# First attention of a two-layer kernel: a pair's sequences side by side in the probabilities, attending on 64x32 parts

**Profiler page.** The page is one execution under the profiler, slowest core; times in us unless marked ns, Lnnn a source line. Parts: engine busy times, 40 slices in busy tenths (PEclk is TensorE's granted clock), DMA queues, the critical chain, the costliest instruction groups (busy, mean ns, idle before and its releaser), DMA issues.

```text
span 886.2 us, 13659 instructions
## 1 busy us (share of the span) xinstructions
PE 853.3 (96%) x5384; PEld 716.2 (81%) x5384; DVE 668.5 (75%) x825; ACT 378.6 (43%) x829; POOL 8.5 (1%) x14
## 2 busy tenths in 40 slices
PE   7899999999999999989999999999999999997997
PEld 6899999998878788877888888888788445787996
DVE  5798887898898998798998885534454777877764
ACT  5776877678752222121221212222222112776562
POOL 1000000000000000000000000000000000000000
PEclk9999999999999999999999999999999999997999
DMA  8102111210624101010010101002736533621000
GB/s 276 43 26 67 45 47 43 67 43 20 214 88 186 36 0 36 1 36 18 18 37 1 55 0 61 1 0 106 285 119 237 200 145 143 284 97 47 1 0 24
DMA packets 26162, 69.79 MB, mean 79 GB/s; under 512 B 3200, under 2 KB 11776, under 8 KB 24064
## 3 DMA queue, kind: packets, MB, share of 16 engines
q1 hardware_dynamic: 25632, 67.53, 21.3%
q0 software_dynamic: 480, 1.57, 0.5%
HBM read 55.98 MB, written 13.11 MB: 78 GB/s over the span
## 4 chain that ended last, share of the span: by engine, by line
PE 74%; DVE 13%; ACT 6%; DMA 4%; issue 2%; SPq 1%; POOL 0%; DVEq 0%; ACTq 0%
PE PS L826 22%; PE PS L877 11%; PE PS L1121 5%; PE PS L1013 5%; PE PS L732 4%; PE PS L955 4%; PE PS L670 4%; ACT prob L1213 4%; PE PS L783 3%; PE PS L1133 2%; PE PS L1058 2%; PE PS L746 2%; PE PS L772 1%; DMA h_dram<-h_tile 1%; DVE spare L1513 1%
## 5 line engine op out<-in xcount | busy, mean ns | idle before, releaser
L826 PE MATMUL PS<-ys,wtabA 128*128 (+1 forms) x576 | 135.3, 390 | 0.8 <-DVE hf L1729 0.8
L826 PEld LDWEIGHTS PS<-ys,wtabA 128*128 128x128 f32 x576 | 107.6, 188 | 24.2 <-issue 1.3
L1300 ACT ACTIVATE sg<-PS 128x512 f32<-128x512 f32 x42 | 25.2, 599 | 187.8 <-PE PS L826 187.8
L826 PE MATMUL PS<-ys,wtabB 128*128 (+1 forms) x384 | 89.7, 389 | 0.0
L826 PEld LDWEIGHTS PS<-ys,wtabB 128*128 128x128 f32 x384 | 72.1, 188 | 15.0
L670 PE MATMUL PS<-xs,w_sb 128*128 128x256 f32 x672 | 82.3, 284 | 0.1
L670 PEld LDWEIGHTS PS<-xs,w_sb 128*128 128x128 f32 x672 | 80.9, 192 | 1.4 <-issue 1.4
L1213 ACT ACTIVATE prob<-prob,negmax 128x64 f32<-128x64 f32 x256 | 62.9, 336 | 8.7 <-DVE negmax L1657 8.6
L877 PE MATMUL PS<-hs,wtabA 128*128 128x512 f32 x272 | 66.5, 389 | 0.0
L1729 DVE TENSOR_TENSOR hf<-sg,PS 128x512 f32<-128x512 f32 x42 | 28.9, 689 | 43.7 <-PE PS L826 23.3
L877 PEld LDWEIGHTS PS<-hs,wtabA 128*128 128x128 f32 x272 | 51.1, 188 | 10.6
(11 more groups left out here) (228 smaller groups left out, 1450.6 us busy)
## 6 DMA issues: line engine op xcount, KB each, us to landing
idx_raw<-in_idx SPq DMA_DIRECT2D x22, 384.0 KB, 3.0
y_dram<-yc SPq DMA_DIRECT2D x8, 512.0 KB, 3.8
y_raw<-y_dram SPq DMA_DIRECT2D x4, 1024.0 KB, 8.3
h_dram<-h_tile SPq DMA_DIRECT2D x16, 256.0 KB, 2.0
out_rows<-out_tile SPq DMA_DIRECT2D x16, 256.0 KB, 2.1
wo_sb<-in_wo SPq DMA_DIRECT2D x1, 4096.0 KB, 13.5
wg_sb<-in_wgate SPq DMA_DIRECT2D x2, 2048.0 KB, 9.0
wu_sb<-in_wup SPq DMA_DIRECT2D x4, 1024.0 KB, 7.7
```

What stands on the lines that cost most here:

```text
L826: mm = nc.tensor.matmul(PS[:, 4 + 2 * (f % 2) + q, :], w[a][:, q * D + k * P:q * D + (k + 1) * P], ys[b][:, k, bass.ds(c * CF, CF)], start ...
```

**Old kernel.**

- time, median of 3 runs: 885.94 us (885.35 to 887.36)
- profiled execution, its time: 887.96 us
- profiled execution, its span: 886.2 us
- PE busy: 853.3 us (96% of the span)
- PEld busy: 716.2 us (81%)
- DVE busy: 668.5 us (75%)
- ACT busy: 378.6 us (43%)
- POOL busy: 8.5 us (1%)
- chain that ended last, by engine: PE 74%, DVE 13%, ACT 6%, DMA 4%

**Reference program.**

```python
q, k, v = (proj(x, W) for W in (Wq, Wk, Wv))              # (b, 16 heads, 64, 32)
q = q * minimum(attention_precision, 4.0)
scores = einsum('bhqd,bhkd->bhqk', q, k) / sqrt(32)
attn = softmax(where(causal, scores, finfo.min), axis=-1)
out = einsum('bhqk,bhkd->bhqd', attn, v)                  # then the output projection Wo
```

**Modification.** The queries on the 128 rows of `prob` were those of two sequences; now the rows are the 64 queries of one sequence for two blocks of heads (`a`), and the two sequences of a pair lie side by side in the columns (`j`). A 128x128 transpose then gives a block without zeros: keys of sequence j on rows 64j to 64j+63. Attending contracts 64 keys on a 64x32 part, 64 query columns at a time: 64 matmuls a turn instead of 32. The order of the scores' loop and where their results go change; their number and shapes do not, though each result now goes to two stretches of 64 columns. Masking on VectorE takes four instructions of 512 elements a turn instead of two of 1024, copying the transposed probabilities on ScalarE four of 128x512 instead of eight of 64x512. The two fills of `probT` with zeros go. Attending's result is announced once a turn instead of once a pair, and `beta` is held for each sequence. The diff, cut to its core:

```diff
-        prob = at("prob", o, [NP_, NH0, S], F32); o += 8192
-        probT = at("probT", o, [NP_, NH0, P], F32); o += 16384
+        prob = at("prob", o, [NP_, KD, 2, 2, S], F32); o += 8192
+        probT = at("probT", o, [NP_, NH0 // 2, P], F32); o += 16384
+        def rows_of(t):
+            return prob[:, t, :, :, :, :].rearrange("p g h j k -> p (g h j) k")
...
-            nc.gpsimd.memset(probT[:, 1, :, :], 0.0).then_inc(zeroed, 1)
...
             def scores(c):
-                for e in range(KD):
+                for half in range(KD // 2):
                     for b in range(BC):
-                        j, t = b % 2, b // 2
-                        for r in range(2):
-                            rows = slice(64 * r, 64 * r + 64)
-                            at_col = (e % 2) * 256 + t * P
-                            mm = nc.tensor.matmul(PS[64 * j:64 * j + 64, 2 * r + e // 2, at_col:at_col + P],
-                                                  qT[rows, e, b * S:(b + 1) * S], kbd[rows, e, b, :], start=True,
-                                                  stop=True, skip_group_check=True)
+                        for a in range(2):
+                            e = 2 * half + a
+                            for r in range(2):
+                                rows = slice(64 * r, 64 * r + 64)
+                                out = PS[64 * a:64 * a + 64, 2 * r + half, :].rearrange("p (h c) -> p h c", h=2)
+                                mm = nc.tensor.matmul(out[:, :, b * S:(b + 1) * S],
+                                                      qT[rows, e, b * S:(b + 1) * S], kbd[rows, e, b, :], start=True,
+                                                      stop=True, skip_group_check=True)
...
             def attend(c):
                 for t in range(NP_):
                     pe.wait_ge(pt_copied, 2 * c + t + 1)
-                    for h in range(NH0):
-                        e, r = h // 4, h // 2 % 2
-                        mm = nc.tensor.matmul(PS[32 * (h % 4):32 * (h % 4) + 32, o_bank(c) + t, e * P:(e + 1) * P],
-                                              v_sb[:, c % 2, t, h * HD0:(h + 1) * HD0], probT[:, t, 8 * r + 2 * e + h % 2, :],
-                                              start=True, stop=True, skip_group_check=True)
-                    mm.then_inc(pv_done, 1)
+                    for e in range(KD):
+                        for j in range(2):
+                            rows = slice(64 * j, 64 * j + 64)
+                            for hh in range(4):
+                                h = 4 * e + hh
+                                at_col = e * P + t * S
+                                mm = nc.tensor.matmul(PS[32 * hh:32 * hh + 32, o_bank(c) + j, at_col:at_col + S],
+                                                      v_sb[rows, c % 2, t, h * HD0:(h + 1) * HD0],
+                                                      probT[rows, t, 4 * (hh // 2) + 2 * (e // 2) + hh % 2, (e % 2) * S:(e % 2 + 1) * S],
+                                                      start=True, stop=True, skip_group_check=True)
+                mm.then_inc(pv_done, 1)
...
             def copy_prob(c):
                 for t in range(NP_):
                     act.wait_ge(pt_done, 2 * c + t + 1)
-                    for h in range(2):
-                        for j in range(2):
-                            src = PS[64 * h:64 * h + 64, 2 * t:2 * t + 2, :].rearrange("p a (m j q) -> p (a m) j q", j=2, q=S)
-                            dst = probT[64 * j:64 * j + 64, t, :, j * S:(j + 1) * S].rearrange("p (m h) q -> p m h q", h=2)
-                            ins = nc.scalar.copy(dst[:, :, h, :], src[:, :, j, :])
+                    for n in range(2):
+                        ins = nc.scalar.copy(probT[:, t, 4 * n:4 * n + 4, :].rearrange("p a b -> p (a b)"),
+                                             PS[:, 2 * t + n, :])
                     ins.then_inc(pt_copied, 1)
...
             def split_out(c):
-                for t in range(NP_):
-                    act.wait_ge(pv_done, 2 * c + t + 1)
-                    nc.scalar.copy(oT[0][:, :, t * P:(t + 1) * P],
-                                   PS[:, o_bank(c) + t, :].rearrange("p (e q) -> p e q", e=KD)).then_inc(ot_hi, 1)
+                act.wait_ge(pv_done, c + 1)
+                for j in range(2):
+                    whole, high, _ = out_part(c, j)
+                    nc.scalar.copy(high, whole).then_inc(ot_hi, 1)
...
-            nc.vector.memset(probT[:, 0, :, :], 0.0).then_inc(zeroed_low, 1)
...
             def scale_and_mask(i):
+                m8 = mask[:, 0:S].unsqueeze(1).to_broadcast([P, NH0 // 2, S])
+                scores_of = PS[:, 0:KD, :].rearrange("p g (h c) -> p (g h) c", h=2)
                 for t in range(NP_):
-                    out = prob[:, t, :, :].rearrange("p (g h) k -> p g (h k)", h=2)
-                    src = PS[:, 0:KD, :].rearrange("p a (e c) -> p (a e) c", e=2)[:, :, t * P:(t + 1) * P]
-                    m2 = mask[:, :].unsqueeze(1).to_broadcast([P, NH0 // 2, 2 * S])
-                    nc.vector.scalar_tensor_tensor(out, src, beta[:, 2 * i + t:2 * i + t + 1], m2,
-                                                   ALU.mult, ALU.add).then_inc(soft, 1)
+                    for j in range(2):
+                        b = 2 * t + j
+                        ins = nc.vector.scalar_tensor_tensor(prob[:, t, :, :, j, :].rearrange("p g h k -> p (g h) k"),
+                                                             scores_of[:, :, b * S:(b + 1) * S],
+                                                             beta[:, BC * i + b:BC * i + b + 1], m8, ALU.mult, ALU.add)
+                    ins.then_inc(soft, 1)
```

More of the change, by code:

```diff
@@ L79, in adaln_ffn_kernel @@
         mask = at("mask", 512, [2 * S], F32)
-        beta = at("beta", 1536, [B // 2], F32)
+        beta = at("beta", 1024, [B], F32)
         lut_sb = at("lut_sb", 1600, [LUTN], F32)
@@ L271, in adaln_ffn_kernel @@
         ident_made = sem("ident_made")
-        zeroed = sem("zeroed")
-        zeroed_low = sem("zeroed_low")
+        ones_made = sem("ones_made")
         beta_ready = sem("beta_ready")
@@ L635, in _ @@
                                     base=0, pattern=[[-1, P]], channel_multiplier=1).then_inc(ident_made, 1)
-            nc.gpsimd.memset(probT[:, 1, :, :], 0.0).then_inc(zeroed, 1)
-            nc.gpsimd.memset(onesr[:, :], 1.0).then_inc(zeroed, 1)
+            nc.gpsimd.memset(onesr[:, :], 1.0).then_inc(ones_made, 1)
             for sb in range(NSB):
@@ L755, in prob_transposes @@
                         mm = nc.tensor.transpose(PS[:, 2 * t + m // 4, (m % 4) * P:(m % 4 + 1) * P],
-                                                 prob[:, t, 2 * m:2 * m + 2, :].rearrange("p a b -> p (a b)"),
-                                                 ident[:, :])
+                                                 prob[:, t, m // 2, m % 2, :, :].rearrange("p j k -> p (j k)"), ident[:, :])
                     mm.then_inc(pt_done, 1)
@@ L1212, in exps, with out_part @@
                 for h in range(NH0):
-                    ins = nc.scalar.activation(prob[:, t, h, :], prob[:, t, h, :], ACT.Exp, bias=negmax[:, t, h:h + 1])
+                    row = rows_of(t)[:, h, :]
+                    ins = nc.scalar.activation(row, row, ACT.Exp, bias=negmax[:, t, h:h + 1])
                 ins.then_inc(exped, 1)
             def copy_prob(c):
-                if c == 0:
-                    act.wait_ge(zeroed, 1)
-                    act.wait_ge(zeroed_low, 1)
                 for t in range(NP_):
                     act.wait_ge(pt_done, 2 * c + t + 1)
-                    for h in range(2):
-                        for j in range(2):
-                            src = PS[64 * h:64 * h + 64, 2 * t:2 * t + 2, :].rearrange("p a (m j q) -> p (a m) j q", j=2, q=S)
-                            dst = probT[64 * j:64 * j + 64, t, :, j * S:(j + 1) * S].rearrange("p (m h) q -> p m h q", h=2)
-                            ins = nc.scalar.copy(dst[:, :, h, :], src[:, :, j, :])
+                    for n in range(2):
+                        ins = nc.scalar.copy(probT[:, t, 4 * n:4 * n + 4, :].rearrange("p a b -> p (a b)"),
+                                             PS[:, 2 * t + n, :])
                     ins.then_inc(pt_copied, 1)
+            def out_part(c, j):
+                bank = PS[:, o_bank(c) + j, :].rearrange("p (e q) -> p e q", q=S)
+                return [bank] + [part[:, :, :].rearrange("p e (t a q) -> p (e t) a q", a=2, q=S)[:, :, j, :] for part in oT]
             def split_out(c):
-                for t in range(NP_):
-                    act.wait_ge(pv_done, 2 * c + t + 1)
-                    nc.scalar.copy(oT[0][:, :, t * P:(t + 1) * P],
-                                   PS[:, o_bank(c) + t, :].rearrange("p (e q) -> p e q", e=KD)).then_inc(ot_hi, 1)
+                act.wait_ge(pv_done, c + 1)
+                for j in range(2):
```

(17 more changed lines are left out.)

**Predicted.** TensorE was taken to set the pace, with attending in its unbroken row of matmuls. 885.9 us, less 3.5 us for attending, plus 1.5 us for the masks, gave 884 us, range 877 to 896 us.

**Outcome.** Slower: a run takes 0.8% more time than it did.

The changed kernel took 893.6 us (median of four runs, 891.65 to 895.21) against 886.53 us for the kernel before: a ratio of 1.008, with a 95% interval of 1.0067 to 1.0093. It became slower by about 7 us, where 884 us and a gain were forecast; the range ended at 896 us.

What follows compares the result with a forecast made beforehand.

Steps and rivals of the forecast that it cites:

- Attending at 1.4 us instead of 1.88 us: Attending on TensorE, as 128 instructions of 64 columns on eight parts, was to take 1.4 us a turn, for 1.88 us.
- The bounds of 0.94 us by columns and 1.9 us by weight loads: Attending on TensorE: 0.94 us by columns alone, at most 1.9 us for 128 weight loads of at most 15 ns.
- A gain of 0.5 us a turn, 3.5 us over seven: Shorter attending on TensorE was to count in full in each of seven turns: 0.5 us each, 3.5 us together.
- Masks at 0.37 us more, 1.5 us in all: VectorE's four mask instructions, 2.75 us for 2.38, were to lengthen the softmax chain, awaited in about every second turn.
- Copies and zeros worth nothing: ScalarE's copies save 2.3 us a turn but lie beside the values; zero fills lie beside transfers: both counted nothing.
- The strongest way to a slower kernel: TensorE cannot start small load-and-matmul pairs faster than 29 ns: attending 3.8 us, kernel about 900 us; any slower result 0.27.

**Why the prediction was wrong.**

The main cause of the slower kernel: TensorE ran out of instructions once a turn. Attending became 128 pairs of load and matmul in 1.42 us, right ahead of 64 pairs of the scores in 1.9 us, and in each of turns 1 to 6 TensorE then stood still for 0.80 to 1.08 us inside the scores, 5.9 us together; the scores themselves, cut in two, took another 2.1 us. With attending changed alone, and all else as before, the pauses were there at the same matmuls and the kernel took 891.3 us; with the first pair of sequences attended twice in turn 0, which adds 64 pairs and moves nothing, they left turns 1 to 6 and the changed kernel fell from 893.6 to 888.5 us. With each pair attended between the values, so that slower matmuls stand among the quick ones, there was no pause either.

Why there: the pauses come every 381 or 382 matmuls. With their loads that is nearly 768 instructions, or three blocks of 256. An estimate from the chain of waits, for the attending of turn 3 and the scores of turn 4: the block that ended after 40 pairs of the scores held the last 88 pairs of attending, 0.98 us at 11 ns, and 40 of the scores, 1.25 us; it was through in 2.2 us, and the next instruction came 1.00 us later, 3.2 us after the block began. The same sum gives 3.0 to 3.3 us in the other turns of this kernel; in turn 7 of the two kernels with the first pair attended twice (the changed one, and the one with attending alone changed) it is 2.4 to 2.5 us, as the packet of instructions began 0.1 to 0.2 us ahead of the block there, and 0.7 to 1.1 us behind its start elsewhere. In all 16 pauses of the four kernels that pause there, TensorE started again 1.2 to 1.7 us after that packet had landed; what it did in that time the traces do not show. Before the change, 128 pairs of attending and scores took 3.79 us, longer than that, so the next block was there in time. The Trainium skill, "Runtime: NRT & Kernel Launch", section "Instruction fetch mechanics", says that an engine's instructions are brought in blocks of 16 KiB or 256 instructions by a queue of its own while the current ones run. The trace agrees, with a 16 KB packet ahead of each pause. The same section of the Trainium skill calls the cost of passing from block to block "mostly hidden"; here up to 1.08 us a turn was not, and 1.79 and 2.07 us where a block was all attending.

Point by point:

- Attending at 1.4 us instead of 1.88 us: right, 1.42 us. The bounds of 0.94 us by columns and 1.9 us by weight loads held; that a value taken between them came this close was luck.
- "A gain of 0.5 us a turn, 3.5 us over seven": the step that failed. It took the gain of one stage as the gain of the turn. The attending became shorter by 0.47 us, but attending and scores together longer by 0.74 to 1.01 us a turn, since the quicker instructions used up a block sooner than the next one came. The pauses, 5.9 us, and the scores cut in two by them, 2.1 us, had no term in the sum.
- Masks at 0.37 us more, 1.5 us in all: the mechanism was right, the size too large. Four instructions took 2.63 us for 2.38 us, 0.25 us more, and lay on the chain in turns 3, 5 and 6: 0.75 us.
- Copies and zeros worth nothing: right as far as the traces show. The copies took half as long, and attending did not start earlier for it, as the values lie in between.
- The strongest way to a slower kernel was said to be a pace of 29 ns for a small pair of load and matmul, with attending at 3.8 us. That did not happen: the pairs ran at 11 ns. The kernel became slower because they ran so fast.

What stays open: in the stretch from turn 0 to turn 6 the profiled executions differ by 5.97 us, nearly all of it accounted for, and the medians of the kernels by 7.1 us. The two profiled executions as wholes differ by 3.7 us only: the changed one came to the stretch 1.6 us sooner and took 0.7 us less behind it. How these parts fall in other executions was not measured.

**What to carry to other kernels.**

More and smaller instructions have a price beyond their own time: count how long the engine takes for each run of 256 instructions in program order, over the borders of stages. Here a run of about 2 us cost about 1 us of standing still, and one of 3.8 us nothing. An idle stretch named "issue" in the middle of one loop, at constant distances in instructions, is the sign; instructions added ahead of it show by its moving, or staying, whether it belongs to the operation or to the count.

**What was not expected of the hardware.**

Doing 64 pairs of instructions more made the kernel 5 us faster, by moving the ends of blocks into stretches of slower matmuls.

Small pairs on eight 64x32 parts follow one another every 11 ns (1.42 us for 128), loads included; on four parts with 128 columns it was 29 ns.

The granted clock sets part of the scatter of these times. The same 24 matmuls of the output projection in turn 6, first in the changed kernel, then in the same kernel with the first pair attended twice (stretch; length; busy time of PE, PEld, DVE, ACT, POOL; granted clock, DMA share, GB/s):

```profile
219.89:222.78 2.89, 2.89 (x33) 2.76 (x40) 2.89 (x3) 1.56 (x3) 0.00 (x0) 1.00 0.00 0
```

```profile
215.05:219.42 4.37, 4.37 (x32) 4.23 (x37) 4.37 (x4) 1.56 (x3) 0.00 (x0) 0.61 0.02 4
```

In the second the clock fell from 2.4 to 1.2 GHz for a part of the stretch, and 1.5 us was lost. TensorE had waited 2.07 us for the softmax just before it, but it had waited 2.08 us in the first as well, with no fall. In this stage the changed kernel with the first pair attended twice had two such falls, and so had the one with each pair attended between the values. The kernel with attending alone changed had one, and none once its first pair was attended twice. Where kernels differ by 3 us or less, a stretch at the same clock in both says more than the whole time; that is why the stretch from the transposes of turn 0 to those of turn 6 is compared here.
